# Linear-attention products in three f32r matmuls in place of one f32 matmul, on one Trainium2 core

## The chip, the cores and the metric

One core of a Trainium2 chip (trn2) runs the whole program. The metric is the device time of one execution in microseconds (us); lower is better.

## The reference

Input `x` is 2 x 1024 rows of 512. Two sublayers follow each other, each `x = x + layernorm(f(layernorm(x)))`.

```python
# attention: 16 query heads, 4 key/value heads, head size 128, rotary q and k
qf = elu(q) + 1 ; kf = elu(k) + 1
state += k_s[:, None] * v_s[None, :] ; z += k_s        # causal scan over time
out = (q_s @ state) / (q_s . z + 1e-6)
f = out @ Wo.T
# FFN: 2048 hidden units, of each group of 4 the two largest in magnitude are kept
h = silu(x @ w_gate) * (x @ w_up)
f = keep_2_of_4(h) @ w_down
```

All of it is float32.

## The kernel before

**Precision.** Most products are made of three f32r matmuls: each operand is split into a high part (a copy rounded to f32r) and a low part (operand less high part), and `three` adds high by high, low by high and high by low in PSUM. Two products are not split: the masked scores times the values, and the state update. They are single matmuls on f32 operands (L542, L552).

**Tiling.** Attention is chunked linear attention. A unit is a batch and a key/value head (8 units); a slot is 128 rows of a unit with its four query heads (64 slots, 8 to a unit). A slot s of the code issues, on TensorE and in this order: for m = s - 1 the output products (L542 scores by values; L545 to L547 queries by state, not in a unit's first slot) into `bank_od` (or `bank_q` late), and the state update (L552, not in a unit's last slot); the scores of s into `bank_s` (L454 to L456, 4 heads at once, 512 columns); the output projection of m2 = s - 2 into `bank_y`; the four transposes of the normalised output of m (L585) into `bank_s`; then query projections for later slots, and in two slots of four also a key or value projection. The four values and the four keys chunks of a step p (4 slots) are transposed by L503 and L510. The last six slots have no projections. After attention comes the FFN.

**Order.** Each engine has its own program, written out by hand with semaphores (`Gate.wait_ge` leaves out waits already passed). What is behind a waiting instruction on the same engine waits too. VectorE's slot: `rotate` (L917 to L926, odd slots), `query_sum` (L931, even slots), `rotate_keys`, the low part of the state (L968), the mask on the scores (L974, writes `Sf`, in tile `scratch`), the denominators (L980, L983) and the normalised output `Tn` (L986), for which L585 waits, then `key_sum`, the output sum (L1002), and the low part `Al` (L1006). ScalarE's slot: key swaps, high part of the state (L776), `values_split` (L724), `key_terms`, `key_split` (L738), `query_split` (L750), `Ah` (L792), `turned_split` (L728), `query_terms` (L743, L744), weight splits (L708). GpSimd's slot: `scaling`, `key_low`, `query_low`, weight low parts, `add`; its subtracts all go through `lo` (L1148). Weights and row tiles are loaded by SP's queue ahead of use. The two tiles `kt_rows` and `v_rows` of the f32 products share their memory with weight buffers of the FFN.

In the listing below are the parts that the change touches.

Of the kernel before, what the change touches and what calls it, by code (L numbers as in the profile page):

```python
# [7 lines left out]
ALU = mybir.AluOpType  # L8
ACT = mybir.ActivationFunctionType
F32 = mybir.dt.float32  # L10
# [156 lines left out]
def build(nc, x, wq, wk, wv, wo, wg, wu, wd, cos_t, sin_t, causal, eye, x1, out):  # L167
    with ExitStack() as ctx:
# [5 lines left out]


        with ExitStack() as early:
            KTr = early.enter_context(nc.sbuf_tensor("kt_rows", [P, 4, P], F32))
            Vr = early.enter_context(nc.sbuf_tensor("v_rows", [P, 4, VP], F32))
        D0h, D2h = sb("d_hi0", [P, W], F32R), sb("d_hi2", [P, VP * 4], F32R)
        Xh = sb("x_hi", [P, 4, KT, W], F32R)  # L180
# [10 lines left out]
        Kl = sb("k_lo", [P, W], F32R)  # L191
        Dk = sb("d_lo0", [P, W], F32R)
        Dv = sb("d_lo2", [P, W], F32R)
        Uh = sb("u_hi", [P, W], F32R)
        Ul = sb("u_lo", [P, W], F32R)
        Ah = sb("a_hi", [P, 4, P], F32R)
# [9 lines left out]

        Wh = [w_hi[:, i, :] for i in range(6)] + [Kh[:, :], Uh[:, :]]
        Wl = [w_lo[:, i, :] for i in range(6)] + [Kl[:, :], Ul[:, :]]
        mhalf, eps_den, eps_ln, sign = [small[:, i:i + 1] for i in range(4)]
        Dh = [D0h[:, :], Ah[:, :, :].rearrange("p c d -> p (c d)"), D2h[:, 0:W]]  # L210
        Dl = [Dk[:, :], Al[:, :, :].rearrange("p c d -> p (c d)"), Dv[:, :]]
        stat = [small[:, 4 + 6 * i:10 + 6 * i] for i in range(4)]
# [91 lines left out]
        pe_s, pe_pv, pe_st, pe_y = sem("pe_s"), sem("pe_pv"), sem("pe_st"), sem("pe_y")  # L304
        act_ksw, act_ke, act_kh, act_ktr = sem("act_ksw"), sem("act_ke"), sem("act_kh"), sem("act_ktr")
        act_vt, act_vr = sem("act_vt"), sem("act_vr")
        act_qe, act_qh = sem("act_qe"), sem("act_qh")
        pe_at = sem("pe_at")
        act_sth, act_ah = sem("act_sth"), sem("act_ah")
        dve_q, dve_x, dve_f = sem("dve_q"), sem("dve_x"), sem("dve_f")  # L310
        dve_k1, dve_k2, dve_kx, dve_kf = sem("dve_k1"), sem("dve_k2"), sem("dve_kx"), sem("dve_kf")
        dve_stl, dve_s = sem("dve_stl"), sem("dve_s")
        dve_den, dve_share, dve_a, dve_al, dve_y = [sem(n) for n in ("dve_den", "dve_share", "dve_a", "dve_al", "dve_y")]
        pool_fl, pool_kl = sem("pool_fl"), sem("pool_kl")

# [134 lines left out]
        def _(pe):  # L450
# [34 lines left out]
            def keys(p):  # L485
                split_wait(g, ("k", p // 2, 0))
                g.wait_ge(dve_xl, 4 * (p // 8 * 2 + p % 2 + 1))
                g.wait_ge(act_ktr, p)
                g.wait_ge(dve_xl, turned[0])
                project(psT[:, :], 4, p // 8 * 2 + p % 2).then_inc(pe_k, 1)  # L490
# [15 lines left out]
            def turn_keys(p):  # L506
                g.wait_ge(dve_kf, p + 1)
                g.wait_ge(act_vr, p + 1)
                for c in range(4):
                    ins = pe.transpose(psT[:, c * P:(c + 1) * P], xk[:, c * P:(c + 1) * P], ident[:, :])  # L510
                ins.then_inc(pe_kt, 1)
# [9 lines left out]
            def slot_a(s):  # L521
# [4 lines left out]
                if 0 <= m < SLOTS:  # L526
                    u, ms, c, p = m // 8, m % 8, m % 4, m // 4
                    t = slice(c * P, (c + 1) * P)
                    first = ms == 0
                    g.wait_ge(dve_s, m + 1)  # L530
                    g.wait_ge(act_vr, p + 1)
                    if m < FREE:
                        g.wait_ge(dve_a, m)
                    else:
                        g.wait_ge(dve_a, m - 1)
                        g.wait_ge(dve_q, 3 * STEPS * 2)
                    if not first:
                        g.wait_ge(dve_stl, 7 * u + ms)
                    for h in range(4):
                        o = sums(m)[:, h // 2, h % 2, :]  # L540
                        qh, ql = big_h[:, p % 2, h, t], big_l[:, p % 2, h, t]
                        ins = pe.matmul(o, Sf[:, h * P:(h + 1) * P], Vr[:, c, :], start=True, stop=first,  # L542
                                        skip_group_check=True)
                        if not first:
                            pe.matmul(o, qh, Sth[:, :], start=False, stop=False, skip_group_check=True)  # L545
                            pe.matmul(o, qh, Stl[:, :], start=False, stop=False, skip_group_check=True)
                            ins = pe.matmul(o, ql, Sth[:, :], start=False, stop=True, skip_group_check=True)  # L547
                    ins.then_inc(pe_pv, 1)
                    if ms < 7:
                        g.wait_ge(act_ktr, p + 1)  # L550
                        g.wait_ge(dve_stl, 7 * u + ms)
                        pe.matmul(psSt[:, 0:VP], KTr[:, c, :], Vr[:, c, :], start=first, stop=True,  # L552
                                  skip_group_check=True).then_inc(pe_st, 1)
# [47 lines left out]
                if s % 4 != 3:  # L601
                    for job in jobs:
                        g.wait_ge(act_ktr, s // 4 + 1)
                        turn(job)
                        turned[0] += 1

            def slot_f(n):
                tick = tick_f(n)
                if n < SLOTS:
                    u, p, j = n // 8, n // 4, n % 4  # L610
                    half = p // 8 * 2 + p % 2
                    g.wait_ge(dve_xl, 4 * TT // 2 + 4 * (half + 1))
                    split_wait(g, ("g", u, j))
                    g.wait_ge(act_sg, n - 1)
                    g.wait_ge(dve_q, 3 * STEPS * 2)
                    g.wait_ge(dve_a, SLOTS - 1)
                    if n > 0:
                        g.wait_ge(dve_al, SLOTS)
                    project(psG[n % 2], j, half).then_inc(pe_g, 1)
                    split_wait(g, ("u", u, j))  # L620
                    g.wait_ge(dve_h, n - 1)
                    g.wait_ge(act_ktr, STEPS)
                    project(psU[n % 2], 4 + j, half).then_inc(pe_u, 1)
# [49 lines left out]
        def _(act):  # L673
# [47 lines left out]
            def values_split(p):  # L721
                g.wait_ge(pe_vt, p + 1)
                g.wait_ge(pe_pv, 4 * p)
                copy(Vr[:, :, 0:P], psT[:, :].rearrange("p (c d) -> p c d", c=4)).then_inc(act_vr, 1)  # L724

            def turned_split(p):
                g.wait_ge(pe_kt, p + 1)
                copy(KTr[:, :, :].rearrange("p c d -> p (c d)"), psT[:, :]).then_inc(act_ktr, 1)  # L728

# [29 lines left out]
            def slot_a(s):  # L759
# [17 lines left out]
                if s % 4 == 0 and 0 < s < SLOTS:  # L777
                    values_split(s // 4)
                for p in range(1, STEPS):
                    if s == k_slot(p) + 1:  # L780
# [85 lines left out]
        def _(dve):  # L866
# [66 lines left out]
            def rotate_keys(p):  # L933
# [10 lines left out]
                dve.tensor_tensor(xk, xk, rotk, ALU.add).then_inc(dve_kx, 1)  # L944

            def key_sum(p):
                g.wait_ge(act_ke, p + 1)
                dve.scalar_tensor_tensor(xk, Ek, 1.0, xk, ALU.min, ALU.add).then_inc(dve_kf, 1)

            def slot_a(s):  # L950
# [19 lines left out]
                if 0 <= s < SLOTS:  # L970
                    g.wait_ge(mask_ld, 16)
                    g.wait_ge(pe_s, s + 1)
                    g.wait_ge(pe_pv, s)
                    dve.tensor_tensor(Sf.rearrange("p (h t) -> p h t", h=4),  # L974
                                      psS[:, :].rearrange("p (h t) -> p h t", h=4),
                                      mask[:, :].rearrange("p (o t) -> p o t", o=1).to_broadcast([P, 4, P]),
                                      ALU.mult).then_inc(dve_s, 1)
                if 0 <= m < SLOTS:
                    g.wait_ge(pe_pv, m + 1)
# [23 lines left out]
                if 0 <= m < SLOTS:  # L1003
# [3 lines left out]
                                      Ah[:, :, :].rearrange("p h t -> p (h t)").bitcast(F32),  # L1007
                                      ALU.subtract).then_inc(dve_al, 1)
                if s % 4 == 3:
                    for job in at(tick, lambda j: turn_tick(*j), [j for j in TURNS if j in LATER]):  # L1010
                        split_x(job)
# [44 lines left out]
            def slot_f(n):  # L1056
# [31 lines left out]
                for job in at(tick, add_tick, ENDING):  # L1088
# [12 lines left out]
            dve.tensor_copy(ones[:, :], Sf[:, 0:P])  # L1101
            dve.tensor_copy(Vr[:, :, P:P + 1], Sf[:, 0:4].rearrange("p (c o) -> p c o", o=1))
            dve.tensor_copy(Vr[:, :, P + 1:P + 2],
                            zero[:, 0:4].rearrange("p (c o) -> p c o", o=1)).then_inc(const_ok, 1)
# [27 lines left out]
            split(6)  # L1132
            split(7)
            query_sum(1)
            rotate(2)
            rotate_sum(2)
# [7 lines left out]
        def _(pool):  # L1144
# [40 lines left out]
            def slot_a(s):  # L1185
                tick = tick_a(s)
                m = s - 1
                for job in at(tick, norm_tick, LATER):
                    scaling(job)
# [101 lines left out]
```

## Time and profile before

| | |
|---|---|
| median of 3 runs | 1280.18 us (1278.87 to 1280.5) |
| the profiled execution | 1280.5 us |
| its span, first to last instruction | 1278.4 us |
| busy: TensorE / VectorE / GpSimd / ScalarE | 1232.3 / 807.9 / 498.8 / 484.6 us |
| mean granted TensorE clock | 0.99 |

In the profile PE is TensorE and PEld its weight loads, DVE VectorE, ACT ScalarE, POOL GpSimd. A matmul's recorded time overlaps the next one's, so the distance from start to start is what one costs in a row of them. f32r operands show as f32 in matmul rows. Vector rows of tile `scratch` cover many buffers; the line tells them apart.

### The profile page before, as it was taken

The numbers are of one execution on the slowest core, as the hardware profiler recorded it, in microseconds if no ns is written. First come the engines' busy times: TensorE is split into PE (matmuls) and PEld (weight loads), VectorE is DVE, ScalarE is ACT, GpSimd is POOL, SyncE is SP. The second block draws the span as 40 slices with busy tenths as digits, with TensorE's granted clock in tenths as the row PEclk, the third lists the DMA queues.
The fourth block names the chain that finished last, engine by engine and source line by source line (L and its number), as shares of the span: only waits on it lengthen the run. The fifth ranks groups of instructions, "written<-read, shape, count | busy, mean of one in ns | idle before, by whom it ended". The sixth has DMA issues, their size and how long they took to land.

```text
span 1278.4 us, 16486 instructions
## 1 busy us (share of the span) xinstructions
PE 1232.3 (96%) x6271; PEld 1037.8 (81%) x6271; DVE 807.9 (63%) x1354; ACT 484.6 (38%) x802; POOL 498.8 (39%) x444
## 2 busy tenths in 40 slices
PE   8889999999999999999998999999999999999996
PEld 7678888788788887887886887888888878888884
DVE  8666666655766666667565655666656755555568
ACT  4433444433444434344434333333333333333322
POOL 6333342323254523334223444344435653333414
PEclk9899999999999999999998999999999999999998
DMA  5421322221323323212212321221213321111103
GB/s 185 107 67 54 86 58 51 68 57 37 96 83 107 91 58 83 62 46 84 50 34 75 107 91 58 67 67 58 58 50 99 98 75 50 43 57 42 50 1 115
DMA packets 50350, 90.33 MB, mean 71 GB/s; under 512 B 6496, under 2 KB 6752, under 8 KB 50272
## 3 DMA queue, kind: packets, MB, share of 16 engines
q1 hardware_dynamic: 50272, 89.29, 24.7%
q8 instruction: 50, 0.82, 0.3%
q14 instruction: 28, 0.23, 0.1%
HBM read 64.09 MB, written 8.39 MB: 57 GB/s over the span
## 4 chain that ended last, share of the span: by engine, by line
PE 81%; DVE 12%; ACT 2%; issue 2%; DMA 2%; SPq 1%; POOL 1%; DVEq 0%
PE bank_q L456 8%; PE bank_q L454 8%; PE bank_q L455 8%; PE bank_od L454 4%; PE bank_od L455 4%; PE bank_od L456 4%; PE bank_t L454 4%; PE bank_t L455 4%; PE bank_t L456 4%; PE bank_od L542 4%; PE bank_y L454 4%; PE bank_y L456 4%; PE bank_y L455 4%; PE bank_s L456 3%; PE bank_s L455 3%; PE bank_s L454 3%
## 5 line engine op out<-in xcount | busy, mean ns | idle before, releaser
L1148 POOL TENSOR_TENSOR big_lo<-scratch,big_hi 128x1024 fp32r<-128x1024 f32 (+1 forms) x64 | 152.2, 2388 | 346.5 <-ACT big_hi L824 214.1
L1148 POOL TENSOR_TENSOR w_lo<-stage,w_hi 128x512 fp32r<-128x512 f32 x96 | 137.1, 1436 | 148.0 <-ACT w_hi L708 147.1
L454 PE MATMUL bank_q<-x_hi,w_hi 128*128 128x512 f32 x440 | 177.7, 404 | 0.0
L456 PE MATMUL bank_q<-x_lo,w_hi 128*128 128x512 f32 x440 | 172.7, 392 | 0.0
L455 PE MATMUL bank_q<-x_hi,w_lo 128*128 128x512 f32 x440 | 171.9, 391 | 0.0
L815 ACT ACTIVATE scratch<-scratch 128x512 f32<-128x512 f32 x64 | 40.4, 632 | 207.1 <-DVE scratch L1069 207.1
L1085 DVE TENSOR_TENSOR y_acc<-bank_od,y_acc 128x512 f32<-128x512 f32 x44 | 30.2, 687 | 118.6 <-PE bank_od L456 118.6
L454 PE MATMUL bank_y<-wout_hi,a_hi 128*128 128x512 f32 x256 | 101.6, 397 | 1.6 <-POOL wout_lo L1148 1.2
L792 ACT CAST a_hi<-bank_s 128x512 fp32r<-128x512 f32 x64 | 37.5, 587 | 165.6 <-PE bank_s L585 165.6
L456 PE MATMUL bank_y<-wout_lo,a_hi 128*128 128x512 f32 x256 | 100.3, 392 | 0.0
L455 PE MATMUL bank_y<-wout_hi,a_lo 128*128 128x512 f32 x256 | 99.6, 389 | 0.0
L542 PE MATMUL bank_od<-v_rows,scratch 128*128 128x130 f32 x488 | 98.2, 291 | 0.0
L456 PEld LDWEIGHTS bank_q<-x_lo,w_hi 128*128 128x128 f32 x440 | 83.0, 189 | 18.3
L455 PEld LDWEIGHTS bank_q<-x_hi,w_lo 128*128 128x128 f32 x440 | 83.3, 189 | 15.9
L454 PEld LDWEIGHTS bank_q<-x_hi,w_hi 128*128 128x128 f32 x440 | 83.1, 189 | 15.4
L1148 POOL TENSOR_TENSOR wout_lo<-stage,wout_hi 128x512 fp32r<-128x512 f32 x28 | 44.4, 1600 | 91.4 <-ACT wout_hi L708 91.4
L542 PEld LDWEIGHTS bank_od<-v_rows,scratch 128*128 128x128 f32 x488 | 75.8, 191 | 3.8
L454 PE MATMUL bank_t<-x_hi,w_hi 128*128 128x512 f32 x192 | 77.2, 402 | 0.9 <-ACT kt_rows L728 0.7
L455 PE MATMUL bank_t<-x_hi,w_lo 128*128 128x512 f32 x192 | 76.5, 398 | 0.0
L456 PE MATMUL bank_t<-x_lo,w_hi 128*128 128x512 f32 x192 | 76.2, 397 | 0.0
L824 ACT CAST big_hi<-scratch 128x512 fp32r<-128x512 f32 x64 | 39.2, 622 | 86.5 <-DVE scratch L1041 76.1
L545 PE MATMUL bank_od<-st_hi,big_hi 128*128 128x130 f32 x212 | 65.2, 308 | 0.0
(238 smaller groups left out, 3146.9 us busy)
## 6 DMA issues: line engine op xcount, KB each, us to landing
scratch<-scratch SPq DMA_DIRECT2D x124, 128.0 KB, 2.4
x_rows<-x SPq DMA_DIRECT2D x56, 256.0 KB, 3.0
stage<-wq SPq DMA_DIRECT2D x32, 256.0 KB, 2.7
stage<-wo SPq DMA_DIRECT2D x32, 256.0 KB, 2.6
stage<-wg SPq DMA_DIRECT2D x32, 256.0 KB, 2.7
stage<-wu SPq DMA_DIRECT2D x32, 256.0 KB, 2.8
stage<-wd SPq DMA_DIRECT2D x32, 256.0 KB, 2.7
x<-x_rows SPq DMA_DIRECT2D x16, 256.0 KB, 2.5
```

What stands on the lines that cost most here:

```text
L454: pe.matmul(ps, whi, xhi, start=first, stop=False, skip_group_check=True)
L455: pe.matmul(ps, wlo, xhi, start=False, stop=False, skip_group_check=True)
L456: return pe.matmul(ps, whi, xlo, start=False, stop=last, skip_group_check=True)
L542: ins = pe.matmul(o, Sf[:, h * P:(h + 1) * P], Vr[:, c, :], start=True, stop=first, skip_group_check=True)
L545: pe.matmul(o, qh, Sth[:, :], start=False, stop=False, skip_group_check=True)
L792: copy(Ah[:, :, :].rearrange("p h t -> p (h t)"), psS[:, :]).then_inc(act_ah, 1)
L815: act.activation(ab[:, i, :], hid[:, i, :], ACT.Abs).then_inc(act_ab, 1)
L824: copy(big_h[:, d % 2, i, :], hid[:, i, :]).then_inc(act_hh, 1)
L1085: dve.tensor_tensor(Y[:, t, :], down_bank(y), Y[:, t, :], ALU.add).then_inc(dve_yf, 1)
L1148: return pool.tensor_tensor(dst, full, hi.bitcast(F32), ALU.subtract)
```

## The change

The scores `Sf` and both factors of the state update are now split too: `Sf` into `Sh` (ScalarE copy) and `Sl` (GpSimd subtract), the transposed values into `Vh` and `Vl`, the transposed keys into `KTh` and `KTl` (ScalarE copies, VectorE subtracts, once in four slots). Each f32 matmul becomes three f32r matmuls. The buffers get a memory of their own, and `KTh`, `KTl`, `Vh`, `Vl` serve as weight buffers in the FFN. Waits on the old copies become waits on the new low parts.

```diff
+        KTh = sb("kt_hi", [P, 4, P], F32R)
+        KTl = sb("kt_lo", [P, 4, P], F32R)
+        Vh = sb("v_hi", [P, 4, VP], F32R)
+        Vl = sb("v_lo", [P, 4, P], F32R)
+        Sh = sb("s_hi", [P, W], F32R)
+        Sl = sb("s_lo", [P, W], F32R)
...
@@ TensorE, keys(p), and the same in turn's callers and slot_f
-                g.wait_ge(act_ktr, p)
+                g.wait_ge(dve_ktl, p)
@@ TensorE, turn_keys(p)
-                g.wait_ge(act_vr, p + 1)
+                g.wait_ge(dve_vl, p + 1)
@@ TensorE, slot_a(s), for m = s - 1
-                    g.wait_ge(dve_s, m + 1)
-                    g.wait_ge(act_vr, p + 1)
+                    g.wait_ge(pool_sl, m + 1)
+                    g.wait_ge(act_vh, p + 1)
+                    g.wait_ge(dve_vl, p + 1)
...
-                        ins = pe.matmul(o, Sf[:, h * P:(h + 1) * P], Vr[:, c, :], start=True, stop=first,
-                                        skip_group_check=True)
+                        pe.matmul(o, sh, Vh[:, c, :], start=True, stop=False, skip_group_check=True)
+                        pe.matmul(o[:, 0:P], sh, Vl[:, c, :], start=False, stop=False, skip_group_check=True)
+                        ins = pe.matmul(o, sl, Vh[:, c, :], start=False, stop=first, skip_group_check=True)
...
-                        pe.matmul(psSt[:, 0:VP], KTr[:, c, :], Vr[:, c, :], start=first, stop=True,
+                        pe.matmul(psSt[:, 0:VP], KTh[:, c, :], Vh[:, c, :], start=first, stop=False,
+                                  skip_group_check=True)
+                        pe.matmul(psSt[:, 0:P], KTh[:, c, :], Vl[:, c, :], start=False, stop=False,
+                                  skip_group_check=True)
+                        pe.matmul(psSt[:, 0:VP], KTl[:, c, :], Vh[:, c, :], start=False, stop=True,
                                   skip_group_check=True).then_inc(pe_st, 1)
@@ ScalarE: values_split writes Vh, turned_split writes KTh; in slot_a(s), behind values_split and ahead of key_terms
+                if 0 <= s < SLOTS:
+                    g.wait_ge(dve_s, s + 1)
+                    g.wait_ge(pe_pv, s)
+                    copy(Sh[:, :], Sf).then_inc(act_sh, 1)
@@ VectorE
+            def values_low(p):
+                g.wait_ge(act_vh, p + 1)
+                dve.tensor_tensor(Vl[:, :, :], psT[:, :].rearrange("p (c d) -> p c d", c=4),
+                                  Vh[:, :, 0:P].bitcast(F32), ALU.subtract).then_inc(dve_vl, 1)
+
+            def turned_low(p):
+                g.wait_ge(act_kth, p + 1)
+                dve.tensor_tensor(KTl[:, :, :].rearrange("p c d -> p (c d)"), psT[:, :],
+                                  KTh[:, :, :].rearrange("p c d -> p (c d)").bitcast(F32),
+                                  ALU.subtract).then_inc(dve_ktl, 1)
@@ VectorE, slot_a(s): the mask; then values_low behind the mask, turned_low behind Al
-                    g.wait_ge(pe_pv, s)
+                    g.wait_ge(pool_sl, s)
...
+                if s % 4 == 0 and 0 < s < SLOTS:
+                    values_low(s // 4)
...
+                if s % 4 == 0 and 0 < s < SLOTS:
+                    turned_low(s // 4)
@@ VectorE, before the slots
             split(7)
+            values_low(0)
             query_sum(1)
+            turned_low(0)
             rotate(2)
@@ GpSimd, slot_a(s), ahead of all else in the slot
+                if 0 <= s < SLOTS:
+                    g.wait_ge(act_sh, s + 1)
+                    lo(Sl[:, :], Sf, Sh[:, :]).then_inc(pool_sl, 1)
```

## Rows read from the trace of the kernel before

**Rows 1.** The page: busy time by engine, and the chain that ended last.
```profile
PE 1232.3 (96%) x6271; PEld 1037.8 (81%) x6271; DVE 807.9 (63%) x1354; ACT 484.6 (38%) x802; POOL 498.8 (39%) x444
...
PE 81%; DVE 12%; ACT 2%; issue 2%; DMA 2%; SPq 1%; POOL 1%; DVEq 0%
```

**Rows 2.** A stretch of attention: length, busy PE, PEld, DVE, ACT, POOL, clock, DMA.
```profile
300.00:400.00 100.00, 97.89 (x556) 84.28 (x556) 63.63 (x110) 41.46 (x66) 43.03 (x40) 1.00 0.31 83
```

**Rows 3.** Groups of instructions by line: busy us, mean ns.
```profile
L542 PE MATMUL bank_od<-v_rows,scratch 128*128 128x130 f32 x488 | 98.2, 291 | 0.0
...
L546 PEld LDWEIGHTS bank_od<-st_lo,big_hi 128*128 128x128 f32 x212 | 40.5, 191 | 0.0
L545 PEld LDWEIGHTS bank_od<-st_hi,big_hi 128*128 128x128 f32 x212 | 40.4, 191 | 0.0
```

**Rows 4.** Timeline of TensorE, slot m = 22: start us, duration us.
```profile
298.76 0.39 PE L456 MATMUL bank_t<-x_lo,w_hi 128*128 128x512 f32 x1
...
300.05 0.43 PE L542 MATMUL bank_od<-v_rows,scratch 128*128 128x130 f32 x2
300.24 0.31 PE L545 MATMUL bank_od<-st_hi,big_hi 128*128 128x130 f32 x1
300.38 0.28 PE L546 MATMUL bank_od<-st_lo,big_hi 128*128 128x130 f32 x1
300.50 0.27 PE L547 MATMUL bank_od<-st_hi,big_lo 128*128 128x130 f32 x1
300.61 0.44 PE L542 MATMUL bank_od<-v_rows,scratch 128*128 128x130 f32 x2
...
301.36 0.47 PE L454 MATMUL bank_s<-big_hi,k_hi 128*128 128x512 f32 x1
301.67 0.39 PE L455 MATMUL bank_s<-big_hi,k_lo 128*128 128x512 f32 x1
```

**Rows 5.** The list of waits: us in total, times, longest us.
```profile
PE bank_s L585 <- DVE scratch L986: 19.9, 15, 4.3
```

**Rows 6.** Timeline of TensorE and VectorE, slot m = 32; idle before in brackets.
```profile
404.18 1.05 PE L542 MATMUL bank_od<-v_rows,scratch 128*128 128x130 f32 x8
404.38 1.23 DVE L917 TENSOR_TENSOR scratch<-bank_q,scratch 128x1024 f32<-128x1024 f32 x1 [1.07 <-PE bank_q L456]
...
409.18 0.69 DVE L986 TENSOR_TENSOR scratch<-bank_od,small 128x512 f32<-128x512 f32 x1
...
409.93 0.66 PE L585 MATMUL bank_s<-ident,scratch 128*128 128x128 f32 x4 [1.02 <-DVE scratch L986]
```

**Rows 7.** Groups of instructions near to the added ones.
```profile
L1006 DVE TENSOR_TENSOR a_lo<-bank_s,a_hi 128x512 fp32r<-128x512 f32 x64 | 44.3, 692 | 26.4 <-ACT a_hi L792 26.4
...
L738 ACT CAST k_hi<-scratch 128x512 fp32r<-128x512 f32 x16 | 9.9, 622 | 6.4 <-PE bank_s L456 6.0 <-DVE scratch L948 0.2
...
L1148 POOL TENSOR_TENSOR big_lo<-scratch,big_hi 128x512 fp32r<-128x512 f32 x32 | 73.9, 2328 | 214.1 <-ACT big_hi L824 214.1
...
L1148 POOL TENSOR_TENSOR k_lo<-scratch,k_hi 128x512 fp32r<-128x512 f32 x16 | 20.8, 1303 | 77.7 <-ACT k_hi L738 77.7
```

**Rows 8.** Timeline of TensorE and VectorE, short slot m = 60.
```profile
709.23 0.48 PE L454 MATMUL bank_s<-big_hi,k_hi 128*128 128x512 f32 x1
...
710.22 0.69 DVE L974 TENSOR_TENSOR scratch<-bank_s,mask 128x512 f32<-128x512 f32 x1
...
712.74 0.60 PE L585 MATMUL bank_s<-ident,scratch 128*128 128x128 f32 x4
713.17 0.39 PE L542 MATMUL bank_od<-v_rows,scratch 128*128 128x130 f32 x2
```

**Rows 9.** Timeline of VectorE and ScalarE at slot 0.
```profile
56.30 0.68 DVE L974 TENSOR_TENSOR scratch<-bank_s,mask 128x512 f32<-128x512 f32 x1
56.42 0.64 ACT L732 ACTIVATE scratch<-scratch 128x512 f32<-128x512 f32 x1 [3.79 <-DVE scratch L944]
```

**Rows 10.** A stretch behind slot m = 57's waits, columns as in rows 2.
```profile
688.00:693.00 5.00, 5.00 (x15) 4.03 (x14) 2.16 (x5) 1.10 (x2) 4.55 (x5) 0.51 0.10 8
```

More of the change, by code:

```diff
@@ L173, in sem @@
             return ctx.enter_context(nc.semaphore(name))
[L176 to L179, printed above, removed]
         Xh = sb("x_hi", [P, 4, KT, W], F32R)
@@ L191, in build @@
         Kl = sb("k_lo", [P, W], F32R)
[L192 to L195, printed above, removed]
+        KTh = sb("kt_hi", [P, 4, P], F32R)
[4 more added lines that the diff above has]
+        Sl = sb("s_lo", [P, W], F32R)
         Ah = sb("a_hi", [P, 4, P], F32R)
@@ L205, in build @@
         small = sb("small", [P, 52])
-        Wh = [w_hi[:, i, :] for i in range(6)] + [Kh[:, :], Uh[:, :]]
-        Wl = [w_lo[:, i, :] for i in range(6)] + [Kl[:, :], Ul[:, :]]
+        Wh = [w_hi[:, i, :] for i in range(6)] + [Kh[:, :], Sh[:, :]]
+        Wl = [w_lo[:, i, :] for i in range(6)] + [Kl[:, :], Sl[:, :]]
         mhalf, eps_den, eps_ln, sign = [small[:, i:i + 1] for i in range(4)]
-        Dh = [D0h[:, :], Ah[:, :, :].rearrange("p c d -> p (c d)"), D2h[:, 0:W]]
-        Dl = [Dk[:, :], Al[:, :, :].rearrange("p c d -> p (c d)"), Dv[:, :]]
+        Dh = [KTh[:, :, :].rearrange("p c d -> p (c d)"), Ah[:, :, :].rearrange("p c d -> p (c d)"),
+              Vh[:, :, :].rearrange("p c d -> p (c d)")[:, 0:W]]
+        Dl = [KTl[:, :, :].rearrange("p c d -> p (c d)"), Al[:, :, :].rearrange("p c d -> p (c d)"),
+              Vl[:, :, :].rearrange("p c d -> p (c d)")]
         stat = [small[:, 4 + 6 * i:10 + 6 * i] for i in range(4)]
@@ L304, in build @@
         pe_s, pe_pv, pe_st, pe_y = sem("pe_s"), sem("pe_pv"), sem("pe_st"), sem("pe_y")
-        act_ksw, act_ke, act_kh, act_ktr = sem("act_ksw"), sem("act_ke"), sem("act_kh"), sem("act_ktr")
-        act_vt, act_vr = sem("act_vt"), sem("act_vr")
+        act_ksw, act_ke, act_kh, act_kth = sem("act_ksw"), sem("act_ke"), sem("act_kh"), sem("act_kth")
+        act_vt, act_vh = sem("act_vt"), sem("act_vh")
         act_qe, act_qh = sem("act_qe"), sem("act_qh")
         pe_at = sem("pe_at")
-        act_sth, act_ah = sem("act_sth"), sem("act_ah")
+        act_sth, act_sh, act_ah = sem("act_sth"), sem("act_sh"), sem("act_ah")
         dve_q, dve_x, dve_f = sem("dve_q"), sem("dve_x"), sem("dve_f")
         dve_k1, dve_k2, dve_kx, dve_kf = sem("dve_k1"), sem("dve_k2"), sem("dve_kx"), sem("dve_kf")
-        dve_stl, dve_s = sem("dve_stl"), sem("dve_s")
+        dve_stl, dve_s, dve_vl, dve_ktl = sem("dve_stl"), sem("dve_s"), sem("dve_vl"), sem("dve_ktl")
         dve_den, dve_share, dve_a, dve_al, dve_y = [sem(n) for n in ("dve_den", "dve_share", "dve_a", "dve_al", "dve_y")]
-        pool_fl, pool_kl = sem("pool_fl"), sem("pool_kl")
+        pool_fl, pool_kl, pool_sl = sem("pool_fl"), sem("pool_kl"), sem("pool_sl")
         pe_g, pe_u, pe_d = sem("pe_g"), sem("pe_u"), sem("pe_d")
@@ L540, in slot_a @@
                         o = sums(m)[:, h // 2, h % 2, :]
+                        sh, sl = Sh[:, h * P:(h + 1) * P], Sl[:, h * P:(h + 1) * P]
                         qh, ql = big_h[:, p % 2, h, t], big_l[:, p % 2, h, t]
-                        ins = pe.matmul(o, Sf[:, h * P:(h + 1) * P], Vr[:, c, :], start=True, stop=first,
-                                        skip_group_check=True)
+                        pe.matmul(o, sh, Vh[:, c, :], start=True, stop=False, skip_group_check=True)
+                        pe.matmul(o[:, 0:P], sh, Vl[:, c, :], start=False, stop=False, skip_group_check=True)
+                        ins = pe.matmul(o, sl, Vh[:, c, :], start=False, stop=first, skip_group_check=True)
                         if not first:
@@ L549, in slot_a @@
                     if ms < 7:
-                        g.wait_ge(act_ktr, p + 1)
+                        g.wait_ge(act_kth, p + 1)
+                        g.wait_ge(dve_ktl, p + 1)
                         g.wait_ge(dve_stl, 7 * u + ms)
-                        pe.matmul(psSt[:, 0:VP], KTr[:, c, :], Vr[:, c, :], start=first, stop=True,
+                        pe.matmul(psSt[:, 0:VP], KTh[:, c, :], Vh[:, c, :], start=first, stop=False,
[3 more added lines that the diff above has]
+                        pe.matmul(psSt[:, 0:VP], KTl[:, c, :], Vh[:, c, :], start=False, stop=True,
                                   skip_group_check=True).then_inc(pe_st, 1)
@@ L602, in slot_a @@
                     for job in jobs:
-                        g.wait_ge(act_ktr, s // 4 + 1)
+                        g.wait_ge(dve_ktl, s // 4 + 1)
                         turn(job)
@@ L621, in slot_f @@
                     g.wait_ge(dve_h, n - 1)
-                    g.wait_ge(act_ktr, STEPS)
+                    g.wait_ge(dve_ktl, STEPS)
                     project(psU[n % 2], 4 + j, half).then_inc(pe_u, 1)
@@ L722, in values_split @@
                 g.wait_ge(pe_vt, p + 1)
-                g.wait_ge(pe_pv, 4 * p)
-                copy(Vr[:, :, 0:P], psT[:, :].rearrange("p (c d) -> p c d", c=4)).then_inc(act_vr, 1)
+                copy(Vh[:, :, 0:P], psT[:, :].rearrange("p (c d) -> p c d", c=4)).then_inc(act_vh, 1)
             def turned_split(p):
                 g.wait_ge(pe_kt, p + 1)
-                copy(KTr[:, :, :].rearrange("p c d -> p (c d)"), psT[:, :]).then_inc(act_ktr, 1)
+                copy(KTh[:, :, :].rearrange("p c d -> p (c d)"), psT[:, :]).then_inc(act_kth, 1)
             def key_terms(p):
@@ L944, in rotate_keys @@
                 dve.tensor_tensor(xk, xk, rotk, ALU.add).then_inc(dve_kx, 1)
+            def values_low(p):
[3 more added lines that the diff above has]
+            def turned_low(p):
+                g.wait_ge(act_kth, p + 1)
+                dve.tensor_tensor(KTl[:, :, :].rearrange("p c d -> p (c d)"), psT[:, :],
+                                  KTh[:, :, :].rearrange("p c d -> p (c d)").bitcast(F32),
+                                  ALU.subtract).then_inc(dve_ktl, 1)
             def key_sum(p):
@@ L1101, in _ @@
             dve.tensor_copy(ones[:, :], Sf[:, 0:P])
-            dve.tensor_copy(Vr[:, :, P:P + 1], Sf[:, 0:4].rearrange("p (c o) -> p c o", o=1))
-            dve.tensor_copy(Vr[:, :, P + 1:P + 2],
+            dve.tensor_copy(Vh[:, :, P:P + 1], Sf[:, 0:4].rearrange("p (c o) -> p c o", o=1))
+            dve.tensor_copy(Vh[:, :, P + 1:P + 2],
                             zero[:, 0:4].rearrange("p (c o) -> p c o", o=1)).then_inc(const_ok, 1)
```

## The prediction

> **What bounds the kernel now.** I read first the page's busy shares and the chain that ended last [rows 1]. TensorE is busy 96% of the span and makes up 81% of the chain; the reader is to see that no other engine comes near it (VectorE 63%). Busy time alone can mislead, so the stretch view comes next: in the middle of attention TensorE is busy 97.89 of 100 us at the full clock, where the Vector, Scalar and GpSimd engines have 36 to 58 us free [rows 2]. So in attention (about 52 to 740 us) TensorE time is kernel time, unless it replaces a wait. Third is the list of waits [rows 5]: TensorE's transposes L585 wait for VectorE's L986 fifteen times, 19.9 us together; by place these are slot m = 0 (4.3 us) and two at the start of each later unit (m = 8, 9, 16, 17 and so on to 57). Those are the only regular holes. The change does nothing to projections, scores, output product or FFN.
>
> **What the change adds to TensorE.** Each product of `Sf` with `Vr`, and each state product of `KTr` with `Vr`, is one f32 matmul in the source, which the trace shows as two instructions (488 records of L542 for the 61 slots that use this bank, two for each of 244 products) [rows 3]. It becomes three f32r matmuls: high by high, high by low (128 columns), low by high. Durations of short matmuls (0.27 to 0.31 us) overlap, so I price by start to start. In one slot, an f32 pair at 300.05 is followed by L545 at 300.24, L546 at 300.38, L547 at 300.50 and the next pair at 300.61 [rows 4]: 0.56 us for five instructions. L545 to L547 are f32r matmuls of exactly the new shape, 130 columns, and go at 0.11 to 0.12. As a second reading, take the whole block: from L456 at 298.76 to L455 at 301.67 are 2.91 us; less two wide matmuls at 0.23 that is 2.45 us for 22 short instructions (4 heads of 5, and the state pair), 0.1113 us each. So the f32 pair costs 0.223 and the triple 0.334: plus one instruction, 0.1113, for each product. There are 64 x 4 products in the output and 8 x 7 in the state, 312: 312 x 0.1113 = **+34.7 us**. Nothing else on TensorE shrinks. Ends of the range: 0.11 and 0.12 by single gaps give 34.3 and 37.4.
>
> L545 and L546 use the same weights (`qh`), and each still has its own load, 212 and 212 [rows 3]; the two new matmuls with `sh` will too.
>
> A rule of the Trainium skill speaks for another result ("TensorE: Matmul & The Clock Gate", section "Back-to-back issue gap"): a lone warm matmul takes its columns at 2.4 GHz plus 2.5 ns, an estimate of 57 ns for 130 columns, by which three would cost 0.17 us and beat the pair's 0.22. The same page puts a weight load at its columns at 1.2 GHz ("LDWEIGHTS"), an estimate of 107 ns for 128, and the 0.111 us of the rows agrees with that one: these short matmuls are paced by their loads here, not by their columns.
>
> **What of it fills holes.** The extra in a slot before its transposes is 5 x 0.1113 = 0.56 us. A wait that comes from work anchored further back is shortened by it. Slot m = 32 shows that: `rotate` (L917) starts at 404.38, right when the queries of the slot before are out, VectorE then works through to L986 at 409.18, and TensorE, which began the slot at 404.18, starts L585 at 409.93 after an idle 1.02 us [rows 6]. Nothing in that chain hangs on the length of L542. So all 15 waits (mean 19.9 / 15 = 1.33) give 0.56 each: **-8.4 us**. Bounds: 0 if VectorE gets as much later as TensorE, 8.4 if none.
>
> **What the change adds elsewhere, and what hides it.** Per slot: a ScalarE copy `Sh` (128x512 from the scratch buffer, like L738, 0.62) and a GpSimd subtract `Sl` (like `k_lo`, 1.30; 2.33 is what the same size takes in the FFN) [rows 7]. Per four slots: two VectorE subtracts from PSUM, `Vl` and `KTl` (like L1006, 0.69). ScalarE +40 us, GpSimd +83, VectorE +22, all against room of 36 to 58 us in each 100.
> The new chain is mask (L974) to `Sh` to `Sl` to the next slot's product. It is tightest in the last six slots, which have no projections. There the score product starts at 709.23, the mask at 710.22, and the next slot's first product at 713.17, 3.94 us after the scores [rows 8]; this distance is not lengthened by the change. The chain needs 0.99 + 0.69 + 0.62 + 1.30 = 3.60, some 3.8 with a hand-over of about 0.05 at each step: it just fits, cost 0. With 2.33 for `Sl` it is 0.9 late, six times, 5.4. All earlier slots have a projection of 2.8 us or more behind the transposes, so there is slack of 2.8.
> Queued behind the new waits: on ScalarE `key_terms`, `key_split`, `query_split` and the copy `Ah`; on GpSimd `scaling`, `key_low`, `query_low` and weight splits. They slip by 1 to 2 us; `Al` is not needed before the next slot's output product, `query_low` and `key_low` not before a slot or two later, so 0. On VectorE `values_low` stands ahead of L986 in every fourth slot, not in those with a wait: 0.99 + 0.60 + 0.60 (the step between two such operations) + 0.18 + 0.21 + 0.69 + 0.05 = 3.3 us after the scores, and the transposes come at 712.74, 3.51 after them: fits. `turned_low` ends about 3 us after the transposes, before the next `rotate` can start. The waits on `dve_ktl` in `keys`, `turn` and FFN are met by then. The moved tiles (`KTh`, `Vh` also as FFN weight buffers) cost no time.
> At the start there is no such cover. `turned_low(0)` puts VectorE 0.60 later, the mask of slot 0 goes from 56.30 to 56.90, and ScalarE's `key_terms`, which started at 56.42 [rows 9], must now let `Sh` pass: 56.90 + 0.68 + 0.62 = 58.20, **+1.8 us**. Behind it stand `query_terms(2)`, `query_sum(2)`, `rotate(3)` and the 4.3 us wait of slot 0, so it is paid in full. Bounds 0 to 3.
>
> **The sum.** 34.7 - 8.4 + 1.8 = +28.1. The profiled execution took 1280.5 (span 1278.4 and 2.1 around it): 1308.6. The median of the runs is 0.3 below the profiled one: **1308 us**.
> The clock gives one more bound. After the waits of slot 57 TensorE ran at a granted 0.51, the 1.2 GHz level, from 688 to 693 [rows 10]; there 12 wide matmuls came 0.43 apart and not 0.23, some 2.7 us with the transposes. Shorter waits may spare it, or the longer wait at the start may bring more: -2.7 to +2.7.
>
> **The rivals.**
> *The new chain decides.* `Sl` runs into VectorE's work on the same memory, takes 2.33, not 1.30, is late in the six short slots (5.4), and stretches what VectorE does ahead of its 15 waits by as much, 1.03 x 15 = 15.5, so they swallow nothing (8.4). For: GpSimd has shown 2.33 for this size. Against: at its time VectorE mostly reads PSUM. It decides from `Sl` above 1.5 us on. Time: 1308.3 + 5.4 + 15.5, and as far as 1338 with the 8.4: about 1330.
> *Faster: columns set the pace.* If a short f32r matmul goes by its columns, 130/512 of 0.23 = 0.058, a triple costs 0.175 and saves 0.048 on the pair: -15.0, with +1.8 at the start, 1267. It decides once the triple is below 0.223. Against: the triples L545 to L547, of that very shape, go at 0.11 a piece [rows 4]. This is also what the Trainium skill's gap rule would make of it.
> *No difference: the repeated weights are not loaded twice.* Then the triple costs as much as the pair, and 1.8 of the start remain: 1282, within the 0.2% (2.6 us) that can be told from no change. Against: the equal load counts of L545 and L546.
>
> **How the numbers follow.** Forecast 0.80, new chain 0.12, columns 0.04, no difference 0.04. The forecast's own ends: below, 34.3 - 8.4 - 2.7 = +23.2, 1303; above, 37.4 - 8.4 + 3 + 5.4 + 2.7, +40, 1320. Eight in ten: 1301 to 1321, which cuts only the outer cases. Slower by over 0.2%: 0.92; within: 0.04; faster: 0.04.
>
> **What would show it.** Right: about 312 more matmul records with as many loads; 3 x 0.11 for each triple; output and state block of a normal slot 3.0 and not 2.45; waits at L585 near 19.9 - 8.4 + 1.8 = 13.3 us; ScalarE busy +40, GpSimd +83; FFN unchanged in length. Wrong: TensorE waiting for GpSimd ahead of the products (a late `Sl`), GpSimd subtracts near 2.3, VectorE L926, L931 or L944 stretched ahead of L585, or triples below 0.07 a piece.

## The result, and the profile after

| | before | with the change |
|---|---|---|
| median | 1280.34 us (4 runs) | 1309.97 us (4 runs, 1308.04 to 1312.62) |
| profiled execution / its span | 1280.5 / 1278.4 us | 1308.9 / 1307.1 us |

The ratio is 1.0232, 95% interval 1.0211 to 1.0254: slower by 29.6 us. Forecast was 1308 (+28.1).

The page of the changed kernel, to be read beside [rows 1]:

```profile
PE 1269.9 (97%) x6583; PEld 1072.7 (82%) x6583; DVE 829.3 (63%) x1386; ACT 521.8 (40%) x866; POOL 572.6 (44%) x508
...
PE 85%; DVE 9%; issue 2%; ACT 2%; POOL 1%; DMA 1%; SPq 0%; DVEq 0%
```

TensorE has 312 more matmuls and as many more loads. ScalarE got 37 us more work (forecast about 40), GpSimd 74 (forecast 83) and VectorE 21; the chain did not move to any of them, its share of VectorE even fell from 12% to 9%.

The timeline of TensorE in the same slot as [rows 4], m = 22:

```profile
311.04 0.40 PE L455 MATMUL bank_t<-x_lo,w_hi 128*128 128x512 f32 x1
...
311.89 0.28 PE L543 MATMUL bank_od<-v_hi,s_hi 128*128 128x130 f32 x1
312.00 0.27 PE L544 MATMUL bank_od<-v_lo,s_hi 128*128 128x128 f32 x1
312.11 0.28 PE L545 MATMUL bank_od<-v_hi,s_lo 128*128 128x130 f32 x1
312.22 0.27 PE L547 MATMUL bank_od<-st_hi,big_hi 128*128 128x130 f32 x1
...
314.51 0.39 PE L454 MATMUL bank_s<-big_hi,k_lo 128*128 128x512 f32 x1
```

A triple takes 0.33 us, as forecast. The block between the wide neighbours is 314.51 - 311.04 = 3.47 and was 2.91; less 0.46 for two wide matmuls that is 3.01 for 27 short ones (4 heads of 6, and the 3 of the state), 0.1115 each.

The list of waits, beside [rows 5]:

```profile
PE bank_s L592 <- DVE scratch L1009: 12.6, 11, 4.8
```

The waits fell by 7.3 us; forecast was 13.3 left. Slot m = 32 (TensorE and VectorE), beside [rows 6]:

```profile
421.02 0.22 PE L543 MATMUL bank_od<-v_hi,s_hi 128*128 128x130 f32 x1
...
420.02 0.69 DVE L963 TENSOR_TENSOR kt_lo<-bank_t,kt_hi 128x512 fp32r<-128x512 f32 x1 [0.69 <-ACT kt_hi L734]
420.63 0.68 DVE L893 BATCH_NORM_STATS2 small<-y_acc 128x6 f32<-128x512 f32 x1
...
421.46 1.23 DVE L927 TENSOR_TENSOR scratch<-bank_q,scratch 128x1024 f32<-128x1024 f32 x1
...
427.00 0.66 PE L592 MATMUL bank_s<-ident,scratch 128*128 128x128 f32 x4 [0.64 <-DVE scratch L1009]
```

The idle time before the transposes went from 1.02 to 0.64, not to 0.46: here VectorE's statistics (L893), pushed back by `turned_low` (L963), delay L927 to 0.44 after the slot's start, where L917 was 0.20 after it. The m = 8, 16, 40, 48 slots have no such work and gave their 0.6 or more (m = 40: 1.40 to 0.56). Slots m = 9 and 17 had only 0.38 and 0.26 to give, m = 33 gave 0.19, and m = 57 gave nothing: 2.19 before, 2.18 now.

The groups added on the other engines, beside [rows 7]:

```profile
L1175 POOL TENSOR_TENSOR s_lo<-scratch,s_hi 128x512 fp32r<-128x512 f32 x64 | 83.4, 1304 | 301.2 <-ACT s_hi L788 301.2
...
L788 ACT CAST s_hi<-scratch 128x512 fp32r<-128x512 f32 x64 | 39.7, 621 | 97.0 <-DVE scratch L995 97.0
...
L963 DVE TENSOR_TENSOR kt_lo<-bank_t,kt_hi 128x512 fp32r<-128x512 f32 x16 | 10.9, 683 | 2.1 <-ACT kt_hi L734 2.0
L958 DVE TENSOR_TENSOR v_lo<-bank_t,v_hi 128x512 fp32r<-128x512 f32 x16 | 10.9, 681 | 2.7 <-ACT v_hi L730 2.7
```

`Sl` takes 1304 ns in the mean of 64, the low end, not 2328. And the short slot m = 61 (all engines), beside [rows 8]:

```profile
741.03 0.45 PE L453 MATMUL bank_s<-big_hi,k_hi 128*128 128x512 f32 x1
...
741.99 0.69 DVE L995 TENSOR_TENSOR scratch<-bank_s,mask 128x512 f32<-128x512 f32 x1 [0.16 <-PE bank_s L455]
...
742.71 0.62 ACT L788 CAST s_hi<-scratch 128x512 fp32r<-128x512 f32 x1 [1.21 <-DVE scratch L995]
...
743.41 1.31 POOL L1175 TENSOR_TENSOR s_lo<-scratch,s_hi 128x512 fp32r<-128x512 f32 x1 [0.54 <-ACT s_hi L788]
...
744.95 0.31 PE L543 MATMUL bank_q<-v_hi,s_hi 128*128 128x130 f32 x1
```

The reader follows the new chain: `Sl` ends at 744.72, 3.69 after the scores, and the product that needs it starts at 744.95 with no idle time noted. It fits by 0.2 us.

The start (VectorE, ScalarE, TensorE), beside [rows 9]:

```profile
56.21 0.68 DVE L995 TENSOR_TENSOR scratch<-bank_s,mask 128x512 f32<-128x512 f32 x1
...
57.45 0.63 ACT L738 ACTIVATE scratch<-scratch 128x512 f32<-128x512 f32 x1
...
68.20 1.11 PE L592 MATMUL bank_s<-ident,scratch 128*128 128x128 f32 x4 [4.84 <-DVE scratch L1009]
```

`key_terms` started 1.03 us later (56.42 before), the transposes 0.96 later (67.24 before). The mask was not late at all, so `turned_low` was hidden in a wait. The wait of m = 57 ends at 713.12 here, and the stretch behind it, beside [rows 10], ran at the full clock in this execution:

```profile
713.50:718.50 5.00, 5.00 (x35) 4.51 (x34) 2.89 (x5) 2.79 (x5) 4.21 (x3) 1.00 0.01 3
```

Slot 57, from the start of its products to that of the next slot's, shrank from 16.4 us to 12.7. One thing came out against the forecast. In the FFN, where no instruction was added and only the place of buffers differs, TensorE is slower. These are the starts of the same two wide matmuls, 1620 apart, before:

```profile
851.74 0.40 PE L454 MATMUL bank_od<-d_hi,big_hi 128*128 128x512 f32 x1
...
1223.66 0.39 PE L454 MATMUL bank_od<-wout_hi,big_hi 128*128 128x512 f32 x1
```

and with the change:

```profile
878.84 0.39 PE L453 MATMUL bank_od<-kt_hi,big_hi 128*128 128x512 f32 x1
...
1252.33 0.39 PE L453 MATMUL bank_od<-wout_hi,big_hi 128*128 128x512 f32 x1
```

371.92 us became 373.49, at the full clock in both: 0.42%, 1 ns for each matmul (the same 16 transposes lie in between in both, and a few short pauses). In attention the wide matmuls are further apart too, 0.2305 us and not 0.2289 in the mean.

### The profile page after: what moved, and what is told of

It is laid out like the page before. It is cut to its first block, busy times and chain, and to the rows that moved or that the text cites. A ratio compares the mean times of both kernels' runs of the same rounds, so it can differ in the third digit from the quotient of the medians.

```text
span 1307.1 us, 17348 instructions
## 1 busy us (share of the span) xinstructions
PE 1269.9 (97%) x6583; PEld 1072.7 (82%) x6583; DVE 829.3 (63%) x1386; ACT 521.8 (40%) x866; POOL 572.6 (44%) x508
## 4 chain that ended last, share of the span: by engine, by line
PE 85%; DVE 9%; issue 2%; ACT 2%; POOL 1%; DMA 1%; SPq 0%; DVEq 0%
PE bank_q L453 8%; PE bank_q L455 8%; PE bank_q L454 8%; PE bank_t L453 4%; PE bank_t L455 4%; PE bank_t L454 4%; PE bank_od L453 4%; PE bank_y L455 4%; PE bank_od L455 4%; PE bank_y L453 4%; PE bank_od L454 4%; PE bank_y L454 4%; PE bank_s L453 3%; PE bank_s L455 3%; PE bank_s L454 3%; PE bank_s L592 2%
## 5 line engine op out<-in xcount | busy, mean ns | idle before, releaser
L1175 POOL TENSOR_TENSOR s_lo<-scratch,s_hi 128x512 fp32r<-128x512 f32 x64 | 83.4, 1304 | 301.2 <-ACT s_hi L788 301.2
L788 ACT CAST s_hi<-scratch 128x512 fp32r<-128x512 f32 x64 | 39.7, 621 | 97.0 <-DVE scratch L995 97.0
L545 PE MATMUL bank_od<-v_hi,s_lo 128*128 128x130 f32 x244 | 67.4, 276 | 0.0
L544 PE MATMUL bank_od<-v_lo,s_hi 128*128 128x128 f32 x244 | 66.8, 274 | 0.0
L543 PE MATMUL bank_od<-v_hi,s_hi 128*128 128x130 f32 x244 | 65.0, 267 | 0.0
```

The source lines that it names most:

```text
L543: pe.matmul(o, sh, Vh[:, c, :], start=True, stop=False, skip_group_check=True)
L544: pe.matmul(o[:, 0:P], sh, Vl[:, c, :], start=False, stop=False, skip_group_check=True)
L545: ins = pe.matmul(o, sl, Vh[:, c, :], start=False, stop=first, skip_group_check=True)
L788: copy(Sh[:, :], Sf).then_inc(act_sh, 1)
L1175: return pool.tensor_tensor(dst, full, hi.bitcast(F32), ALU.subtract)
```

## The experiments

Ratios are to runs of the kernel before on the same chip, with their 95% interval.

**1. Is the slower pace chance?** The kernel before, unchanged.

> The kernel before, unchanged, as a control. In the trace of the changed kernel everything on TensorE ran about 0.4% slower than in the trace before: 60 wide matmuls in the FFN took 13.68 us and not 13.63, and the FFN grew by 2.2 us though nothing in it was changed. Theory A (a matter of the single execution): the ratio is 1.000, and this new trace may show either pace. Theory B (the moved buffers slow the matmuls that read them): this trace shows the pace of before, 13.60 to 13.65 for 60, and every kernel with the new buffers the other. Waits at the transposes near 19.9 us in 15, and the clock falls in slot 57 as before if that is a property of the kernel.

1280.87 us, ratio 1.0004 (0.9995 to 1.0013). The 1620 matmuls took 371.88 us and slot 57 lost its clock again (16.7 us). Theory A falls: the pace repeats. Experiments 2 to 4, all with the new buffers, had 373.47 to 373.50.

**2. The side work without the extra matmuls.**

```diff
-                        pe.matmul(o, sh, Vh[:, c, :], start=True, ...)
-                        pe.matmul(o[:, 0:P], sh, Vl[:, c, :], ...)
-                        ins = pe.matmul(o, sl, Vh[:, c, :], ...)
+                        ins = pe.matmul(o, Sf[:, h * P:(h + 1) * P], Vh[:, c, :].bitcast(F32), start=True, ...)
...
+                        pe.matmul(psSt[:, 0:VP], KTh[:, c, :].bitcast(F32), Vh[:, c, :].bitcast(F32), ...)
```

> The changed kernel with its ScalarE, GpSimd and VectorE work, buffers and waits, but each product again as one f32 matmul: Sf by Vh, and KTh by Vh, read as f32 (the low parts are made and not used, so the values and keys are only as exact as f32r). My theory, that the time is in TensorE's 312 extra instructions: before + 1.8 us of the start, less what a rearranged wait gives, 1279 to 1284. Rival, that the new chain mask, Sh, Sl decides: it is still there in full, so 1300 or more.

1283.98 us, ratio 1.0026 (1.0015 to 1.0036), +3.8. The new chain with all its waits is there and costs next to nothing: that rival is out. The other 26.0 us of the change are what TensorE's extra instructions bring, with all that hangs on them. They are 34.7 by the rows; what is taken off is, in the profiled executions, 5.8 of waits at the transposes (18.4 here, 12.6 with the change) and about 2 in slot 57, which took 14.2 us here, with part of its stretch at the lower clock, and 12.7 with the change, at the full clock and with 5 instructions more.

**3. Two f32r matmuls in place of one f32.** The middle matmul of each product is left out, and with it the low part of the values.

```diff
-                        pe.matmul(o[:, 0:P], sh, Vl[:, c, :], start=False, stop=False, skip_group_check=True)
...
-                        pe.matmul(psSt[:, 0:P], KTh[:, c, :], Vl[:, c, :], start=False, stop=False, ...)
```

> The changed kernel without its middle matmuls (high scores by low values, high keys by low values; these terms are left out of the result). Each product is then two f32r matmuls, as many instructions as the f32 pair has. If a short instruction costs 0.111 us whatever it is: the same time as side_work_only within 2 us, 1279 to 1284, some 27 below the changed kernel. If an f32 pair is dearer or cheaper than two f32r matmuls, the difference between these two kernels shows it: at 57 ns for each f32r matmul (columns as the pace) this one would be near 1250.

1283.90 us, ratio 1.0026 (1.0016 to 1.0036): the time of experiment 2 to 0.1 us. An f32 matmul of this size costs what two f32r matmuls do. From its timeline, a head of five:

```profile
301.61 0.27 PE L543 MATMUL bank_od<-v_hi,s_hi 128*128 128x130 f32 x1
301.72 0.27 PE L544 MATMUL bank_od<-v_hi,s_lo 128*128 128x130 f32 x1
301.83 0.28 PE L546 MATMUL bank_od<-st_hi,big_hi 128*128 128x130 f32 x1
```

**4. Columns or loads.** The middle matmul over 32 columns.

```diff
-                        pe.matmul(o[:, 0:P], sh, Vl[:, c, :], ...)
+                        pe.matmul(o[:, 0:HALF // 2], sh, Vl[:, c, 0:HALF // 2], ...)
```

> The changed kernel with the middle matmul of each product over 32 columns and not 128 (96 columns of the low values are left out). My theory, that the weight load of 128 columns sets the pace and not the moving columns: no change against the changed kernel, 1309 to 1311. Rival, that columns at 2.4 GHz set it: 312 x 96 / 2400 = 12.5 us less, 1297.

1310.26 us, ratio 1.0230 (1.0216 to 1.0244), the time of the changed kernel. In the timeline the start distances shift, but the triple stays at 0.34:

```profile
300.02 0.28 PE L543 MATMUL bank_od<-v_hi,s_hi 128*128 128x130 f32 x1
300.14 0.23 PE L544 MATMUL bank_od<-v_lo,s_hi 128*128 128x32 f32 x1
300.21 0.31 PE L545 MATMUL bank_od<-v_hi,s_lo 128*128 128x130 f32 x1
300.36 0.27 PE L547 MATMUL bank_od<-st_hi,big_hi 128*128 128x130 f32 x1
```

A quarter of the columns saves nothing, so the columns do not set the pace. That the 128-column weight load does is argued and not shown: the load's own size was not varied, and a fixed cost for each instruction would give the same times. The Trainium skill ("TensorE: Matmul & The Clock Gate", "LDWEIGHTS") puts a load at its columns at 1.2 GHz, an estimate of 107 ns for 128, near the 0.1115 us from start to start; the recorded duration of a load is 191 ns [rows 3].

**5 and 6. The place in memory.** Once the changed kernel with two buffers in front, as before; once the kernel before with its two behind `k_lo`, where the change has them.

```diff
+        KTh = sb("kt_hi", [P, 4, P], F32R)
+        Vh = sb("v_hi", [P, 4, VP], F32R)
         Xh = sb("x_hi", [P, 4, KT, W], F32R)
...
-        KTh = sb("kt_hi", [P, 4, P], F32R)
...
-        Vh = sb("v_hi", [P, 4, VP], F32R)
```

> The changed kernel with kt_hi and v_hi placed ahead of x_hi in memory, which puts x_hi and all tiles up to k_lo where they lay in the kernel before (4128 bytes further on). Nothing else changes. Theory B (place in memory sets TensorE's pace): the pace of before comes back, 1620 wide matmuls of the FFN in 371.9 us and not 373.5, in attention as well, and the time falls by about 0.42% of the matmul-bound 1250 us or somewhat less, to 1305 to 1307. If the pace hangs on something else, nothing changes: 1310.

> The kernel before with its two front buffers (kt_rows with d_hi0, v_rows with d_hi2) placed behind k_lo, where the changed kernel has its own, so that x_hi and the tiles behind it lie where they do in the changed kernel. Theory B: the slower pace appears without the change, 1620 wide matmuls in 373.5 us, and the time rises by 4 to 5 us to 1284 or 1285. Otherwise 1280.

Changed kernel with the buffers in front: 1303.69 us, ratio 1.0182 (1.0168 to 1.0196), 371.94 us for the 1620. Kernel before with them moved: 1285.57, ratio 1.0037 (1.0023 to 1.0050), 373.51 us:

```profile
855.57 0.39 PE L454 MATMUL bank_od<-d_hi,big_hi 128*128 128x512 f32 x1
...
1229.08 0.39 PE L454 MATMUL bank_od<-wout_hi,big_hi 128*128 128x512 f32 x1
```

Both ways it is the place: 5.7 us by the medians without any other change (4.7 by the ratio, with 2.9 to 6.4 as its interval), 6.3 taken back with it.

**7. Is it the 32 bytes?**

```diff
+        front = sb("front", [P, 8])
         Xh = sb("x_hi", [P, 4, KT, W], F32R)
```

> The changed kernel with 32 unused bytes per partition in front of x_hi and all that follows. The kernels with the quick pace have x_hi at 4128 bytes, which is 64 x 64 + 32; those with the slow pace at 0. If only the 32 bytes matter (an alignment), the pace comes back here too, 1620 wide matmuls in 371.9 us, and the time goes to 1304. If the 4 KB matter, it stays at 373.5 and 1310. The tiles from kt_hi on move by 32 bytes as well here, which front_buffers did not do to those behind v_hi, so a third value is possible and would leave this open.

1309.41 us, ratio 1.0220 (1.0206 to 1.0235), 373.52 us. 32 bytes do not bring the pace back. Which tile has to lie where, and why the place matters at all, is open.

**8. How near the new chain is.** The subtract of `Sl` made twice.

```diff
+                    pool.tensor_tensor(zero, Sf, Sh[:, :].bitcast(F32), ALU.subtract).then_inc(pool_dm, 1)
+                    g.wait_ge(pool_dm, s + 1)
                     lo(Sl[:, :], Sf, Sh[:, :]).then_inc(pool_sl, 1)
```

> The changed kernel with the subtract of Sl made twice, first into an unused buffer, then as before; the second waits for the first. The new chain from the scores to the next product grows by some 1.35 us, from about 3.75 to 5.1, against a distance of 3.92 in the six short slots and over 6 in all others. My theory (the chain has slack, little in the short slots): TensorE waits for GpSimd about 1.2 us ahead of the products of the short slots, some 7 us in all, and nowhere else: 1316 to 1318. Rival (the chain decides in many slots already): 64 x 1.35 = 86 us, or a good part of it.

1322.90 us, ratio 1.0333 (1.0319 to 1.0347), 13 us over the changed kernel, where 7 were expected. At the end of five of the short slots TensorE now waits for GpSimd, as in this row. By the list of waits its matmuls idle 4.2 us there in all and its weight loads 5.4; the five slots grew by 0.8 to 1.8 us, 6.1 together:

```profile
748.93 0.33 PE L543 MATMUL bank_od<-v_hi,s_hi 128*128 128x130 f32 x1 [0.93 <-POOL s_lo L1175]
```

Slots 28, 32 and 33 wait 0.7, 1.4 and 1.3 us longer at the transposes, though none was expected there. In slots 28 and 32 GpSimd's small row operations (up to L1195) stand behind the second subtract, ScalarE waits for them ahead of `turned_split`, and so `turned_low` and L927 behind it are late. This execution also ran two stretches at the granted 0.50, the 1.2 GHz level, that the changed kernel's did not: one right behind slot 33's wait (446 to 449 us) and one in slot 57, which took 14.4 us and not 12.7, some 1.6 us for each. The chain was near its limit where I had put it, and in a few places more; with 64 x 1.3 us added it cost 13, the clock included.

**9. Sh behind key_terms.**

```diff
@@ ScalarE, slot_a(s)
-                if 0 <= s < SLOTS:
-                    g.wait_ge(dve_s, s + 1)
-                    g.wait_ge(pe_pv, s)
-                    copy(Sh[:, :], Sf).then_inc(act_sh, 1)
                 for p in range(1, STEPS):
...
                         key_split(p)
+                if 0 <= s < SLOTS:
+                    g.wait_ge(dve_s, s + 1)
+                    g.wait_ge(pe_pv, s)
+                    copy(Sh[:, :], Sf).then_inc(act_sh, 1)
```

> The changed kernel with the copy Sh behind key_terms and key_split on ScalarE and not ahead of them. In slot 0 this gives key_terms its place back: key_terms starts near 56.4 us, and the first transposes (L592), which came at 68.2 us with the change and at 67.2 before, come at about 67.2 or, with the copy ahead of query_terms still, 67.7. If the start cost came from turned_low and not from this order, they stay at 68.2.

A single run, 1309.12 us. The start of slot 0 lay 0.5 us later in this execution (61.34, not 60.83), so I count from it: the transposes came 6.79 us behind it and not 7.37. In the eight kernels that have the changed order this distance is 7.35 to 7.39, in the five without the change 6.23 to 6.86. So the order on ScalarE is worth 0.6 us, and with it taken back the distance lies among those of the kernels without the change.

**10. The anchor of the second wait, in the kernel before.** ScalarE's output weight splits ahead of `query_terms`.

```diff
+                for k in pieces_at(tick, "o"):
+                    split(k)
                 if s % 2 and s + 5 < 2 * STEPS * 2:
                     query_terms((s + 5) // 2)
-                for k in pieces_at(tick, "qkvogud"):
+                for k in pieces_at(tick, "qkvgud"):
```

> The kernel before, with ScalarE's four output weight splits ahead of query_terms in the slot where both stand. The second wait of each unit (m = 9, 17 and so on) comes from a chain that runs through query_terms, which waits for a transfer, and then through these splits to VectorE's low parts. With the splits first, VectorE gets them 2 us sooner, and query_terms ends 2 us later than it did, so query_sum starts about 0.8 us sooner. Expected: 0.8 us less in each of 7 waits, in slot 57 also the waits for wout gone and the clock kept: 5 to 9 us less, 1271 to 1275. If the chain is not anchored there: 1280.

1267.94 us, ratio 0.9904 (0.9891 to 0.9918): 12 us less than before, where 5 to 9 were expected. ScalarE in slot m = 32, where the splits came at 414.27 and now stand ahead of the transfer's landing:

```profile
408.44 2.17 ACT L708 CAST wout_hi<-stage 128x512 fp32r<-128x512 f32 x4
410.51 1.06 ACT L743 ACTIVATE scratch<-scratch 128x1024 f32<-128x1024 f32 x1
```

and the waits of this kernel, six fewer than in [rows 5]:

```profile
PE bank_s L585 <- DVE scratch L988: 14.3, 9, 4.3
```

Slot 57 shrank from 16.4 to 11.4 us. The second wait of a unit is gone in all but it.

**11 and 12. Both kernels with fewer waits.** On top, the sum of the rotated queries moved behind L986 in the first slot of six units.

```diff
-                    rotate_sum((s + 5) // 2)
+                    if s % 8 != 1 or s in (1, 57):
+                        rotate_sum((s + 5) // 2)
...
+                if s % 8 == 1 and s not in (1, 57) and s + 5 < 2 * STEPS * 2:
+                    rotate_sum((s + 5) // 2)
                 for p in range(1, STEPS):
                     if s == k_slot(p) + 1:
                         key_sum(p)
```

> The kernel before with the output weight splits ahead of query_terms, as in o_first_before, and in the first slot of a unit (m = 8, 16 to 48) the sum of the rotated queries (L926, 1.23 us) behind L986 and not ahead of the mask. In those slots VectorE is what TensorE's transposes wait for (1.2 to 1.6 us, 6 slots with m = 56 left as it is). The transfer and query_terms start 2.1 us later, which costs up to 0.6 us in the next slot. Expected against o_first_before (1268): 6 x 1.2 less and up to 6 x 0.6 more, 1261 to 1265.

> The changed kernel with the same two steps and with kt_hi and v_hi in front. Next to best_before it differs by the change alone, at equal placement of x_hi. My theory, that the change costs 312 x 0.111 = 34.7 us on TensorE and gets part back only from waits: where these are gone it costs all of it, 34 to 36 us more than best_before plus about 1 at the start, so 1296 to 1300. If instead the cost did not depend on the waits, the difference would stay at the 23.8 us of front_buffers to before.

Before: 1266.91 us, ratio 0.9893 (0.9879 to 0.9907), the same as experiment 10 within noise, and not the 1261 to 1265 that were expected. Its waits stand again at 9 (12.1 us), only one slot on: with the transfer later, `query_sum` waits for `query_terms`, as in m = 9:

```profile
157.72 1.23 DVE L933 SCALAR_TENSOR_TENSOR scratch<-scratch 128x1024 f32<-128x1024 f32 x1 [3.53 <-ACT scratch L744]
```

With the change and the front buffers: 1304.15 us, ratio 1.0178 (1.0163 to 1.0193), no better than experiment 5 and above the 1296 to 1300 that were expected. Its waits were 11.9 us in 9, so here the change filled 0.2 us of them. Between the two the change costs 37.2 us by the medians and 33.7 by the spans of the profiled executions (1299.2 and 1265.5, at granted clocks of 0.992 and 0.991). The runs of the changed one fell into two groups, 1301 at a mean granted clock of 0.992 and 1304 at 0.988 to 0.989, so the size is less sure than the sign: it costs more than the 23.8 us that it did at equal placement over the kernel before, as there is less to fill.

## Why the prediction was right, and where it was not

**TensorE bounds attention and the price is one instruction for each product.** Right. 0.1115 us per short matmul against 0.1113, 312 of them. Experiment 3 shows that an f32 product costs what two f32r matmuls do, experiment 4 that 32 columns in the middle matmul cost what 128 do. That the weight loads set this pace, as the prediction says, fits both and is not shown. The gap that the Trainium skill ("TensorE: Matmul & The Clock Gate", "Back-to-back issue gap") gives for a lone matmul, an estimate of 57 ns here, is not what these take, ahead of each of which stands a weight load. For streams of loads and matmuls the same section gives about 81 ns at 128 columns; 0.1115 us is above that too.

**The extra fills waits, -8.4.** Right in kind, and near in the sum partly by luck. The waits of the later units fell by 7.8 us, which is 0.56 for each of the 14; that of slot 0 grew by 0.6. But the prediction let each of them give 0.56 without looking at what each had. Of the 7.8, m = 9, 17, 32, 33 and 57 gave 1.2 in place of 2.8, and m = 41 and 49 gave 0.84 and 1.15, all they had. Those two are gone in experiment 2 as well, without the extra matmuls: the transfer that `query_terms` waits for landed sooner there (in slot 41 `query_terms` starts 1.74 us behind the transposes and not 2.46). So the matmuls themselves filled 5.8 us of waits. Terms one and two were 26.3 us together and the change less experiment 2 is 26.0; the 2.6 between 5.8 and 8.4 were made up mostly by the clock of slot 57, some 2 us.

**The side work is hidden.** Right: 3.8 us with all of it, and experiments 5 and 6 account for more than that. The reserve of the short slots was put at 0.1 to 0.2 us and measured at 0.2. It was not free everywhere: in experiment 2 the waits of m = 32 and 33 are 0.2 and 0.4 us longer than before.

**The start, +1.8.** Mis-sized: +1.0 between the two profiled executions, and 0.5 to 1.1 from the slot's own start, by which of the kernels without the change it is compared with. The 0.6 for `turned_low` was counted as if VectorE had no free time there; it waited 0.4 us ahead of `rotate_keys` and one of its operations ran 0.4 us shorter.

**"The moved tiles cost no time", and "FFN unchanged in length".** This step failed. Their place costs 5.7 us (experiment 6). I had looked at waits and at races for the same buffer, and not at what a shift of every tile up to `k_lo` does to the matmuls that read them.

**The clock** was given as plus or minus 2.7. In the profiled execution the fall behind slot 57 was gone. The slow stretch after slot 0's wait was longer by about 1 us, but so it was in experiment 1, in the kernel before, so that is no effect of the change. In experiments 7 to 9 slot 57 took 14.3 us: it had its fall, shorter than before.

The terms now: placement +5.7, the extra instructions with what they fill and the clock that they bring back +26.0, and the rest of the side work, start and slot 57 together, about -2 (experiment 2 less experiment 6): +29.7 against 29.6 measured. This sum closes by its making, as the parts are differences between runs. The forecast of +28.1 came near partly by luck, because the missed 5.7 was set off by the start and by slot 57, which shrank by 3.7 us.

## What to carry to other kernels

For matmuls with about 128 moving columns count instructions: here an f32 one is worth two f32r ones, so a split into three loses. When TensorE is 98% busy, look for waits whose chain is anchored outside its own work; they give part of any added time back, each at most what it has, and they are also where time can be had (12 us here, by the order of two jobs on ScalarE). A change that moves buffers needs a control with the buffers moved alone.

## What the runs showed of the hardware

- With the 4128 bytes of two buffers taken from in front of `x_hi` to `k_lo`, 1620 wide f32r matmuls take 373.5 us and not 371.9, in six kernels on the one side and eight on the other without exception; 32 bytes in place of 4128 do not undo it.
- An f32 matmul of 130 moving columns costs what two f32r ones do (1283.98 and 1283.90 us for the whole kernel).
- A matmul of 32 moving columns between two of 130 costs as much as one of 128 (0.34 us for the triple).
- GpSimd's 128x512 subtract took 1.30 us in the mean of 64 in attention, although VectorE was at work; the FFN's of `big_lo`, beside VectorE operations with both inputs in SBUF, 2.33. That the inputs are the reason was not tested.
